# Shifting the attention heads half a body forward in a software-pipelined state-space and attention layer

### What is the reference?

```python
h = _layernorm(x) * (1 + ca) + sa
x = x + ga * mamba(h)      # per sequence: conv, silu, dt = softplus(..), scan over t, y @ W_out
h = _layernorm(x) * (1 + cb) + sb
# attention, per sequence and head:
q = x @ Wq[h]; k = x @ Wk[h]
mix_v = one_hot(top2(x @ Ws)) * sigmoid(top2 values)      # [t, head, expert]
v[h, t] = sum_e mix_v[t, h, e] * (x @ Wv[e])[t]
attn = softmax(q * scale @ k.T) @ v
mask_o = one_hot(top2(x @ Wd)).sum()
out[t] = sum_h,e mask_o[t, h, e] * (attn[h, t] @ Wo[e].T)
x = x + gb * out
```

### What does the change do?

Five things change together.

- The heads of pair k run from slot 16 of body k+1 to slot 15 of body k+2, where they ran from slot 0 to slot 31 of body k+2. There is one body fewer (-1 to 9). Output steps of the first sequence now lie in slots 1 to 10 and those of the second in slots 18 to 28. The normalised input hT2 is handed over one sequence at a time.
- Values are mixed for the first sequence and then the second (eight spreads of 1024 columns in two buffers, where there were four of 2048 in one), at slots 12.5 to 18.5, with the fetch of each sequence's values at slots 15 and 20 (both had come after all eight mixes, at 24 and, in the next body, at 1). V2 becomes a ring of four buffers of 512 columns, attn one of two, and zT has a tile of its own.
- The spreads, for the mixing and for the output, move from GpSimd to VectorE.
- The copies of the queries move from VectorE to ScalarE.
- The setup loads x and the state block's weights first and waits for these only; the turning of the attention's weights becomes eight steps in body 0.

```diff
-        plan(1.5, ("A2b", "attn", 1))
-        plan(1.0, ("A2b", "store", 1, 3), scalar=2.5)
-        plan(2.5, ("A2b", "read", 1))
-        plan(1.0, ("A2a", "fetch", 1))
-        plan(4.5, ("A2b", "spread", 1))
+        plan(1.5, ("A2a", "attn", 0))
+        plan(1.0, ("A2a", "store", 0, 3))
+        plan(2.5, ("A2a", "read", 0))
+        plan(4.5, ("A2a", "spread", 0))
         for j in range(4):
-            plan(6.5 + j, ("A2b", "z", 1, j), scalar=7.0 + j)
+            plan(6.5 + j, ("A2a", "z", 0, j), scalar=7.0 + j)
...
-        plan(12.0, ("A0", "refetch"))
-        for rc in range(4):
-            t = 13.5 + 2 * rc
-            plan(t, ("A0", "mix", rc, 0), scalar=t + 0.5)
-            plan(t + 1, ("A0", "mix", rc, 1), scalar=t + 1.5)
-            for s in range(2):
-                plan(t + 1 + s, ("A0", "put", rc, s))
-            if rc < 3:
-                plan(t + 1, ("A0", "spread", rc + 1))
-        plan(24.0, ("A0", "fetch", 0))
+        plan(11.5, ("A0", "refetch"))
+        for f, t in enumerate((12.5, 13.0, 13.5, 14.0, 15.5, 16.5, 17.5, 18.5)):
+            plan(max(t - 1.5, 10.5), ("A0", "spread", f))
+            plan(t, ("A0", "mix", f), scalar=t + 0.5)
+            plan(t + 1, ("A0", "put", f))
+        plan(15.0, ("A0", "fetch", 0))
+        plan(20.0, ("A0", "fetch", 1))
...
+        plan(3.0, ("SU", "rows"))
+        for i in range(8):
+            plan(4.0 + 1.5 * i, ("SU", "turn", i))
...
-        LAG = {"M0": 1, "M1": 0, "M2": -1, "A0": -1, "A1": -2, "A2a": -2, "A2b": -3}
-        FIRST, LAST = -1, NP + 2
+        LAG = {"SU": 0, "M0": 1, "M1": 0, "M2": -1, "A0": -1, "A1": -2, "A2a": -2, "A2b": -2, "A2c": -1}
+        FIRST, LAST = -1, NP + 1
+        SHIFT, HAND = 16, 6
...
+        def head(b, n):
+            n -= SHIFT
+            return b + LAG["A1"] + 1 + n // SLOTS, n % SLOTS
...
# sync: x, then 12 loads of the state block, then 6 of the heads
+            sp.dma_start(xa[:, :, :], x_pairs[0]).then_inc(s_xa.sem, 16)
+                for dst, src in state_loads:
+                    sp.dma_start(dst, src).then_inc(w_state.sem, 16)
+                for dst, src in head_loads:
+                    sp.dma_start(dst, src).then_inc(w_heads.sem, 16)
...
# scalar: the fetch of the mixed values, and the query copy
                 elif name == "fetch":
                     s = a[0]
-                    act.wait_ge(s_vw.sem, s_vw.at(k, 128))
+                    for ring in s_vw:
+                        act.wait_ge(ring.sem, ring.at(k, 16 * (s + 1)))
...
+            def copy_q(k, n):
+                act.wait_ge(s_q.sem, s_q.at(k, n + 1))
+                act.wait_ge(s_sc.sem, s_sc.at(k, 2 * n - 2))
+                nc.scalar.activation(qs[:, n % 2, :, :].rearrange("p j t -> p (j t)"), Q[:, :], ACT.Copy).then_inc(s_qs.sem, 1)
...
                 for i in range(SLOTS):
-                    if heads and i + 1 < SLOTS:
-                        exps(k, i + 1)
+                    (k, n), (k1, n1) = head(b, i), head(b, i + 1)
+                    if n == 0 and is_pair(k):
+                        hand_over(k)
+                    if is_pair(k1):
+                        exps(k1, n1)
+                    k3, n3 = head(b, i + 3)
+                    if n3 % 2 == 0 and is_pair(k3):
+                        copy_q(k3, n3 // 2)
...
# vector: the spreads, on GpSimd before
+                elif (stage, name) == ("A0", "spread"):
+                    f = a[0]
+                    half, rc = divmod(f, 4)
+                    dve.wait_ge(s_mixT.sem, s_mixT.at(k, 1))
+                    dve.wait_ge(s_vm.sem, s_vm.at(k, f - 1))
+                    if f < 2 and is_pair(k - 1):
+                        dve.wait_ge(s_z.sem, s_z.at(k - 1, BD_AFTER))
+                    nc.vector.tensor_tensor(bd[:, f % 2], grow(mixT[:, 8 * rc:8 * rc + 8, :], 2, 8),
+                                        grow(grow(mask_v[:, 8 * half:8 * half + 8], 1, 8), 3, H), ALU.mult).then_inc(s_bd.sem, 1)
+                elif name == "spread":
+                    s = a[0]
+                    dve.wait_ge(s_z.sem, s_z.at(k, 4 * s))
+                    nxt = k + 1 if 4 * s >= BD_AFTER else k
+                    if is_pair(nxt):
+                        dve.wait_ge(s_vm.sem, s_vm.at(nxt, 8))
+                    dve.wait_ge(s_moT.sem, s_moT.at(k, s + 1))
+                    nc.vector.tensor_tensor(bdo[:, :, :, :], grow(moT[:, :, :], 2, 8), grow(grow(mask_o, 1, 32), 3, NE),
+                                            ALU.mult).then_inc(s_bdo.sem, 1)
```

More of the change, by code:

```diff
@@ L183, in build @@
         SETUP_DVE = 15
+        N_STATE, N_HEADS = 12, 6
         def bank(name):
@@ L215, in build @@
                                                                 sig("chosen"), sig("sg"), sig("mix"))
-        s_pp, s_ps, s_p2, s_mixT, s_bd, s_vm, s_v2 = (sig("pp", 4), sig("ps", 4), sig("p2", 64), sig("mixT"), sig("bd", 4),
+        s_pp, s_ps, s_p2, s_mixT, s_bd, s_vm, s_v2 = (sig("pp", 4), sig("ps", 4), sig("p2", 64), sig("mixT"), sig("bd", 8),
                                                       sig("vm", 8), sig("v2", 8))
         s_v = [sig("v0", 64), sig("v1", 64)]
-        s_pw, s_vw, s_aw = sig("pw", 64), sig("vw", 128), sig("aw", 128)
-        s_hT2, s_cht, s_chc = sig("hT2"), sig("cht"), sig("chc")
+        s_pw = sig("pw", 64)
+        s_vw = [sig(f"vw{j}", 32) for j in range(4)]
+        s_aw = [sig("aw0", 64), sig("aw1", 64)]
+        s_hT2, s_cht, s_chc = sig("hT2", 2), sig("cht"), sig("chc")
         s_q, s_qs, s_sc, s_mx, s_ex, s_tp, s_pt, s_pv, s_oa = (sig("q", SLOTS // 2), sig("qs", SLOTS // 2), sig("sc", SLOTS), sig("mx", SLOTS),
@@ L285, in build @@
-        plan(18.0, ("A2a", "attn", 0))
+        plan(19.0, ("M0", "transpose"), scalar=19.5)
+        plan(18.0, ("A2b", "attn", 1))
+        for part in range(3):
+            plan(21.5 + 4 * part, ("A2c", "store", 0, part))
         for part in range(4):
[L287 to L291, removed]
+            plan(5.5 + 4 * part, ("A2b", "store", 1, part))
@@ L292, in build @@
+        plan(18.5, ("A2b", "read", 1))
+        plan(20.5, ("A2b", "spread", 1))
         for j in range(4):
-            plan(23.5 + j, ("A2a", "z", 0, j), scalar=24.0 + j)
+            plan(23.5 + j, ("A2b", "z", 1, j), scalar=24.0 + j)
             plan(21.0 + j, ("M0", "project", j), vector=21.0 + j)
-        plan(28.0, ("A2a", "out", 0), vector=28.5)
+        plan(28.0, ("A2b", "out", 1), vector=28.5)
         plan(22.5, ("M0", "conv", 0), vector=21.5)
@@ L323, in has @@
         def has(stage, b):
+            if stage == "SU":
+                return isinstance(b, int) and b == 0
             return is_pair(b + LAG[stage])
+        def head(b, n):
+            n -= SHIFT
+            return b + LAG["A1"] + 1 + n // SLOTS, n % SLOTS
         def run(eng, body):
@@ L339, in _ @@
         def _(sp):
[L341 to L351, removed]
+            state_loads = [(cst[:, :], const), (c_stage, c_in), (wmod_stage, wmod), (w_in[:, :], W_in),
+                           (a_neg[:, :, :], A_log.rearrange("(a p) n -> p a n", p=P)),
+                           (cw[:, :, :], conv_w.rearrange("(a p) n -> p a n", p=P)),
+                           (cb[:, :], conv_b.rearrange("(a p) -> p a", p=P)), (w_x[:, :, :], W_x.rearrange("(a p) n -> p a n", p=P)),
+                           (w_dt[:, :], W_dt), (bdt[:, :], b_dt.rearrange("(a p) -> p a", p=P)),
+                           (d_skip[:, :], D.rearrange("(a p) -> p a", p=P)),
+                           (w_out[:, :, :], W_out.rearrange("(a p) n -> p a n", p=P))]
@@ L352, in _ @@
+            head_loads = [(wq_stage, Wq.rearrange("h d c -> d h c")), (wk_stage, Wk.rearrange("h d c -> d h c")),
+                          (wv_stage, Wv.rearrange("(a e) d c -> (e d) a c", e=2)),
+                          (ws_stage, Ws.rearrange("h e c -> (h e) c")), (wd_stage, Wd.rearrange("h e c -> (h e) c")),
+                          (wo_stage, Wo.rearrange("e f d -> f e d"))]
+            sp.dma_start(xa[:, :, :], x_pairs[0]).then_inc(s_xa.sem, 16)
             with nc.allow_non_contiguous_dma(reason="three vectors of 256 values, channels on partitions"):
-                for dst, src in loads:
-                    sp.dma_start(dst, src).then_inc(w_small.sem, 16)
@@ L355, in _ @@
-            sp.wait_ge(su_gate.sem, su_gate.at(0, 1))
-            sp.dma_start(gate_dram.rearrange("g n c -> n g c"), gate_rows).then_inc(su_pool.sem, 16)
+                for dst, src in state_loads:
+                    sp.dma_start(dst, src).then_inc(w_state.sem, 16)
+                for dst, src in head_loads:
+                    sp.dma_start(dst, src).then_inc(w_heads.sem, 16)
             def step(k, stage, name, *a):
-                if (stage, name) == ("M0", "norm"):
-                    sp.wait_ge(s_xn.sem, s_xn.at(k, 0))
-                    sp.dma_start(xa[:, :, :], x_pairs[k]).then_inc(s_xa.sem, 16)
+                if (stage, name) == ("SU", "rows"):
```

(131 more changed lines are left out.)

127 lines of the change are left out of this document (41 added, 86 removed).

### Where does the old version spend its time?

The page is one execution under the profiler, slowest core; times in us unless marked ns, Lnnn a source line. Parts: engine busy times, 40 slices in busy tenths (PEclk is TensorE's granted clock), DMA queues, the critical chain, the costliest instruction groups (busy, mean ns, idle before and its releaser), DMA issues. The chain is left out here.

```text
span 1781.6 us, 25105 instructions
## 1 busy us (share of the span) xinstructions
PE 1459.3 (82%) x8187; PEld 1120.9 (63%) x8187; DVE 1228.8 (69%) x1496; ACT 812.7 (46%) x1998; POOL 211.1 (12%) x68
## 2 busy tenths in 40 slices
PE   3366566888989889889988899888988999988995
PEld 2112243657666667767666776667675777788885
DVE  0399888798869776876869775975878775523230
ACT  1322413544555445544555454544564454435551
POOL 0000030013010320113010210113011201030000
PEclk9867767888999999888999999997999999999996
DMA  3031334444452561634362552544363545334222
GB/s 63 20 135 58 112 88 118 91 109 123 95 107 78 127 148 36 138 86 129 85 122 88 141 113 54 132 110 104 78 126 97 130 95 88 69 82 74 44 47 46
DMA packets 242735, 168.71 MB, mean 95 GB/s; under 512 B 175280, under 2 KB 212384, under 8 KB 242592
## 3 DMA queue, kind: packets, MB, share of 16 engines
q1 hardware_dynamic: 76192, 124.97, 23.0%
q10 hardware_dynamic: 166400, 41.95, 17.6%
HBM read 120.21 MB, written 46.68 MB: 94 GB/s over the span
## 5 line engine op out<-in xcount | busy, mean ns | idle before, releaser
L1095 DVE TENSOR_REDUCE nmax<-S 128x2 f32<-128x512 f32 x256 | 175.6, 686 | 299.7 <-PE S L587 299.6
L512 PE MATMUL Y<-bx,cst 128*128 128x512 f32 x512 | 287.4, 690 | 47.5 <-DVE bx L992 47.5
L610 PEld LDWEIGHTS O<-v,PTs 128*128 128x128 f32 x2048 | 279.1, 198 | 64.5 <-issue 53.6
L587 PE MATMUL S<-hT,qs 128*128 128x256 f32 x1024 | 294.2, 414 | 25.1 <-DVE qs L1090 24.0
L985 DVE TENSOR_TENSOR_SCAN bx<-dA,bx 128x1024 f32<-128x1024 f32 x128 | 296.6, 2318 | 13.2
L808 ACT ACTIVATE Pm<-S,nmax 128x256 f32<-128x256 f32 x512 | 236.6, 470 | 106.8 <-DVE nmax L1095 90.0
L610 PE MATMUL O<-v,PTs 128*128 128x64 f32 x2048 | 265.3, 274 | 0.0
L725 ACT ACTIVATE dA<-dt,a_neg 128x510 f32<-128x510 f32 x256 | 169.9, 716 | 152.8 <-DVE bx L985 99.2
L587 PEld LDWEIGHTS S<-hT,qs 128*128 128x128 f32 x1024 | 191.8, 208 | 50.0 <-DVE qs L1090 29.4
L512 PEld LDWEIGHTS Y<-bx,cst 128*128 128x128 f32 x512 | 111.7, 224 | 177.2 <-issue 124.0
L596 PE MATMUL PT<-cst,Pm 128*128 128x128 f32 x1024 | 171.0, 293 | 62.1 <-ACT PTs L815 59.3
(11 more groups left out here) (121 smaller groups left out, 1425.7 us busy)
## 6 DMA issues: line engine op xcount, KB each, us to landing
Bb<-bc_rows SPq DMA_DIRECT2D x64, 512.0 KB, 4.5
Cb<-bc_rows SPq DMA_DIRECT2D x64, 512.0 KB, 5.6
mixed_rows<-V SPq DMA_DIRECT2D x64, 256.0 KB, 2.2
v<-mixed_rows ACTq DMA_DIRECT2D x64, 256.0 KB, 6.4
attn_rows<-attn SPq DMA_DIRECT2D x64, 256.0 KB, 2.5
A2b<-attn_rows ACTq DMA_DIRECT2D x64, 256.0 KB, 6.5
proj_rows<-V SPq DMA_DIRECT2D x32, 256.0 KB, 2.1
P<-proj_rows ACTq DMA_DIRECT2D x32, 256.0 KB, 6.4
```

The lines of the kernel that those rows point to most:

```text
L512: last = nc.tensor.matmul(Y[m][:, :], ident, bx[:, c % 3, j, :], start=(c < 2 and j == 0), stop=(c >= NCH - 2 and j == 1))
L587: last = nc.tensor.matmul(S[i % 2][:, it * L:(it + 1) * L], qs[:, i // 2 % 2, i % 2, it * P:(it + 1) * P], hT2[:, s * L:(s + 1) * L], star ...
L610: last = nc.tensor.matmul(O[:, o:o + DH], PTs[:, i % 2, jt, it * P:(it + 1) * P], v[:, s, jt * H + h, :], start=(jt == 0), stop=(jt == 1))
L1095: nc.vector.tensor_reduce(nmax[:, i % 2, :], S[i % 2][:, :].rearrange("p (i j) -> p i j", i=2), AX.X, ALU.max, negate=True).then_inc(s_mx. ...
```

### How long did it take before?

| | whole span | 43.2 to 128 us | 128 to 322 us | 874 to 1058 us |
|---|---|---|---|---|
| TensorE matmuls | 1459.3 us (82%) | 39.90 us | 121.23 us | 161.04 us |
| VectorE | 1228.8 us (69%) | 52.35 us | 172.62 us | 146.35 us |
| ScalarE | 812.7 us (46%) | 23.41 us | 57.05 us | 93.52 us |
| GpSimd | 211.1 us (12%) | 1.01 us | 21.20 us | 26.36 us |
| granted TensorE clock | - | 0.74 | 0.73 | 0.95 |

### What happened to the run time?

The edit saved 3.1% of the run time.

The changed kernel took 1730.1 us (median of four; 1719.16 to 1735.51) against 1783.3 us for the kernel before beside it: a ratio of 0.9691, 95% interval 0.9637 to 0.9746, so 53 us or 3.1% faster. The forecast was 1736 us, between 1700 and 1770. The profiled execution took 1719.16 us, the fastest of the four; its span is 1717.3 us, 64 us less than the 1781.6 us of before, so what the two traces show together is 11 us more than what the medians show.

The account below looks back on a forecast made before the run. A pipeline set by the sum of its bodies, full ones held mostly by TensorE with VectorE close behind. From 1781.7 us, -51 (start -28, end -59, body 1 +36) and +5 for full bodies gave about 1736 us, between 1700 and 1770.

Parts of the forecast that it names:

- the engine moves: Full bodies: VectorE loses 87.3 us of copies, gains 125 us of spreads (+38); TensorE's 30.1 us of spread waits mostly go.
- the refetch: Full bodies: one slot, 6 us, before the first mix while loads take 6.4 us to land; priced within the +5 us.
- The start: Pipeline fill: without turning the heads' weights and with fewer loads awaited, first norm at about 18 us, not 46.33: -28 us.
- The end: Drain after the last hand-over: half a pair's heads leave the 118 us body of heads alone: -59 us.
- Body 1: Second half of body 1 takes in half a pair's heads and grows from 62 to about 98 us: +36 us.
- Full bodies: Six full bodies: VectorE's extra work, TensorE's vanished spread waits, and refetch with ScalarE's slot 15 wait, together +5 us.
- The other side: Full bodies: ScalarE's slot 15 wait and issues plus VectorE's spreads cost 9 us each, 54 us, ending at 1785; slower 0.05.

### Why was the prediction right, and where its steps missed?

The changed kernel took 1730.1 us against 1783.3 before, and the forecast was 1736. The total is right, partly by luck: the start and the end were read well, but the terms between them (body 1, body 2, the engine moves, the refetch) were off, and they largely cancelled. A body is one round of the pipeline in 32 slots; a full body holds a pair's scan and 32 heads. Lengths of stretches are from profiled executions; those of the two kernels differ by 64 us where the medians differ by 53.

**The main cause.** By the ratios the gain is 3.1%, or 55 us, in three steps. The kernel before with only the spreads moved to VectorE and the query copies to ScalarE took 1759.1 us (ratio 0.9833), so the engine moves are worth about 30 us. The changed kernel with the heads' weights turned in the setup again took 1752.8 us (0.981), so taking them out of the start is worth about 21 us. What is left between these two kernels, for the shift of the heads, the new mixing order and the earlier loads together, is 4 us, give or take 14: as it stood the shift was worth nothing that can be told from the scatter. It took about 50 us off the end, and the bodies before gave 35 of them back: from the first scan to the last it took 1224.1 us with the engine moves alone and 1259.4 in the changed kernel. What they gave back goes with the late refetch, below: with it one slot earlier the same stretch takes 1191.9 us.

**The start: forecast -28 us, first norm at 18 us.** Right. It starts at 16.0 us in place of 46.3, and the first scan is 30.5 us earlier. 22 of these 30 us are the turning of the heads' weights, and 8 come with the earlier loads.

**The end: forecast -59 us, half a pair's heads less in a stretch with little else.** Right in kind and nearly in size. From the last scan's start to the end it took 405.5 us in place of 470.5. But the old order with the engine moves alone took 455.3 us there, so 15 of the 65 us belong to the moves and about 50 to the shift. The output steps behind the last head, 36.7 us, are as long as before (36.5).

**Body 1: forecast +36 us for taking in the first half of a pair's heads.** It grew by 9 us (154.2 to 163.2). The step split the time between the first scan and the first heads evenly, 123 us for each of bodies 0 and 1; they took 100.6 and 154.2. Its body 1 with heads, half of 123 and half of 197 us, comes to about 160 us, which was met; what it had wrong is that the body was that long already. Before, body 1 had TensorE busy 100.5 of 154.2 us at a granted clock of 0.70, with VectorE at 128.7 us; with the heads in it TensorE was busy 128.3 us, the clock read 0.83 and VectorE stayed at 131.3 us. Here are both bodies, before and after:

```profile
183.50:337.70 154.20, 100.50 (x300) 56.98 (x301) 128.70 (x135) 47.10 (x86) 19.27 (x6) 0.70 0.38 98
```

```profile
152.00:315.20 163.20, 128.34 (x580) 92.11 (x581) 131.25 (x157) 77.90 (x181) 2.93 (x2) 0.83 0.41 103
```

Nearly twice the matmuls (300 to 580) cost TensorE 28 us more of busy time and the body 9, as TensorE had 54 us free there.

**Full bodies: forecast +5 us for all, with moves and refetch together.** Bodies 2 to 6 grew by 23 us, 13 of them in body 2. That body now holds the output steps of both sequences of the first pair, where it held one (TensorE's instructions in it went from 920 to 1019), a term that the forecast left out. For the rest the small sum hid two large terms of opposite sign.

The first is the engine moves, which the forecast took as a small cost and which alone took about 30 us off the old kernel. The step counted VectorE's own work, +38 us, and TensorE's waits for spreads. It did not ask why the same operation on 1024 columns was 1218 ns in its median and 1428 and 1310 ns in its two means before. That was GpSimd: each of the 23 products and scans that began while a spread ran there ended only after it, and products took up to 4689 ns. Over 128 of each, (1428 - 1216) and (1310 - 1218) ns are 27 and 12 us of VectorE, and the normalised rows lost another 29 us in the same way (64 of them, 47 us of busy time, 18 with the spreads off GpSimd). So with the moves VectorE's busy time fell, from 1228.8 to 1185.5 us, where the count had it rise. The query copies alone on ScalarE made the old kernel 6 us slower, so the copies are not what paid. How much of the 30 us is VectorE no longer being held and how much is TensorE's waits for spreads (36.1 us idle before the mixing products, 16.7 with the moves) was not separated, nor were the spreads moved alone; they also became shorter (1216 ns for 1024 columns, where GpSimd took 4051 for 2048). Little of it showed in bodies 3 to 6, which the moves left at 197.9 us.

The second is the refetch, the four loads that bring the projected rows (P) back from DRAM for the mixing products. The prediction named it (one slot before the first mix, loads of 6.4 us) and priced it at a few microseconds in all. It was the largest cost that any run measured: with value products, their stores and the refetch one slot earlier the changed kernel took 1630.6 us, 100 us less. In a full body TensorE stood 8.6 us before the first mix, with P's loads under way and the DMA engines busy 99% of the time. The 6.4 us from issue to landing are for one of four loads, and they leave out the issuing, which took ScalarE another 6.2 us as it stood right behind two broadcasts of 512 KB. Of the 92 us between the two profiled spans, 60 are the idle time of the mixing products (69.3 to 8.8 us) and 20 are TensorE's busy time (1408.4 to 1388.5 us), whose granted clock went from 0.909 to 0.932; the other 12 are not assigned.

That the late refetch hid the shift's worth shows in the same slot given to the old order with the engine moves: it took 37 us off there (ratio 0.9627), against 100 here. With the refetch in time in both, new order and setup are worth 0.9627 - 0.9144, or 86 us, and without the start's 30 the shift with its mixing order is worth about 56, give or take 11, where the forecast had it at 23 (-59 and +36). Why P's issues take some 6 us behind the broadcasts and 3 ahead of them is only argued. In the traces that order and that length go together, and in the changed kernel's last refetch, with no broadcast near, the issues took 3.1 us, but no run changed the broadcasts alone.

**The other side: 9 us lost in each full body by ScalarE's wait at slot 15, for the mixed values.** Bodies 3 to 6 grew by 2.6 us each, and the stand was at slot 12, for P, not at slot 15. The mechanism was of the right kind, a refetch through DRAM that stops ScalarE, but at the other fetch.

### What carries over to other kernels?

What a shorter start and a shorter end of a pipeline save can be read from the starts of its stages. Here it reached the total only as far as a new wait in the full bodies did not eat it, so compare the length of a full body as well, and read each body's length from the trace rather than an average of two. Price a round trip through DRAM as store, issue of all its loads, and landing, with whatever transfers were issued just before it; one slot more of distance was worth more here than every other part of the change. And where an operation's mean is far above its median, look for the engine that it met before counting a move of work as a pure addition.

### What did the runs show that was not expected?

- Issuing the four loads of P, 256 KB each, held ScalarE for 4.5 to 6.8 us right behind a pair of 512 KB broadcasts (the second issued 1.0 to 2.1 us before, as in six of the eight traces), and for 2.8 to 3.4 us in each kernel's last refetch, with no broadcast near.
- The spreads on GpSimd held several kinds of VectorE work that began beside them: products up to 4689 ns (median 1218) and normalised rows up to 3730 ns (median 338) in the kernel before, scans up to 5623 ns (median 2292) in the changed kernel with its spreads put back.
- The first scan of the changed kernel came 30 us earlier and its last scan within a microsecond of where it was, a sign in one line that the middle had given the start's gain back.
